# Causal cross-attention and a mixture of experts: mask and shift of the last two pairs taken in the score banks

## What was changed

In steps 1 and 2 of the last body (scores of pairs 30 and 31), TensorE first writes the mask of the pair into the score bank, as a product of the identity and the mask in bfloat16, and adds the scores on top. VectorE takes the maximum straight from the bank and subtracts it on the way from the bank to `probs`, for both halves; there is no separate addition of the mask, and no shift on GpSimd or of the upper half in `probs`. In step 1 GpSimd normalises both halves (before, VectorE had the upper one); in step 2 the division stays. The low parts of the gate and up weights are both split after that normalising on GpSimd, and the high parts on ScalarE stand between and behind the two exponentials.

```diff
@@ GpSimd, body
                     if not (last and s == 3):
-                        halves = (0,) if late else (0, 1)
-                        shift(pair + 1, (s + 1) % 2, halves)
-                        if last and s == 1:
-                            weight_low(0)
+                        halves = (0,) if last and s == 2 else (0, 1)
+                        if not late:
+                            shift(pair + 1, (s + 1) % 2)
                         if last and s == 2:
                             weight_low(2)
                         normalise(pair + 1, (s + 1) % 2, halves)
                         if last and s == 1:
+                            weight_low(0)
                             weight_low(1)
@@ TensorE, scores
-            def scores(pair, s):
+            def scores(pair, s, mask_too=False):
                 for half in range(2):
                     at_least(pe, masked, 2 * (pair - 1) + half + 1)
+                    if mask_too:
+                        nc.tensor.matmul(score_bank[half][:], ident_b[:],
+                                         maskb[:, bass.ds(pair, 1), :].to_broadcast([P, 8, SEQ]),
+                                         start=True, stop=False)
                     for b in range(2):
                         last = nc.tensor.matmul(score_bank[half][b * SEQ:(b + 1) * SEQ, :], ...
-                                                start=True, stop=True)
+                                                start=not mask_too, stop=True)
@@ TensorE, body
-                    late = last and s >= 2
+                    late = last and s == 3
-                        scores(pair + 1, (s + 1) % 4)
+                        scores(pair + 1, (s + 1) % 4, last and s >= 1)
-                    pe.wait_ge(probs_made, PAIRS * 2 - 4 + s - 1 if late else 2 * pair + 1)
+                    pe.wait_ge(probs_made, 2 * pair + 1)
@@ ScalarE, exponentials and body
-                if late and half == 1:
-                    act.wait_ge(shifted_late, late)
-                else:
-                    act.wait_ge(shifted, 2 * (PAIRS - 2) + late if late else 2 * pair + half + 1)
+                act.wait_ge(masked if late else shifted, 2 * pair + half + 1)
...
-                    if last and s == 1:
-                        weight_high(0)
-                    if last and s == 2:
-                        weight_high(2)
...
-                        if last and s in (1, 2) and j == 0:
-                            weight_high(2 * s - 1)
+                        if last and s in (1, 2) and j in (0, 2):
+                            weight_high(2 * s - 2 + j // 2)
@@ VectorE
-            def shift_upper(pair, buf):
-                heads = slice(8, 16)
-                dve.wait_ge(max_made, 2 * pair + 2)
-                sub(probs[:, buf, heads, :], probs[:, buf, heads, :],
-                    row_max[:, heads].unsqueeze(2).to_broadcast([P, 8, SEQ])).then_inc(shifted_late, 1)
+            def maximum_in_bank(pair, half):
+                heads = slice(8 * half, 8 * half + 8)
+                dve.wait_ge(scores_done, 2 * pair + half + 1)
+                nc.vector.tensor_reduce(row_max[:, heads], score_bank[half][:].rearrange("p (h k) -> p h k", k=SEQ),
+                                        AX_X, ALU.max).then_inc(max_made, 1)
+
+            def shift_from_bank(pair, buf, half):
+                heads = slice(8 * half, 8 * half + 8)
+                dve.wait_ge(max_made, 2 * pair + half + 1)
+                if half == 0:
+                    dve.wait_ge(pt_done, 2 * pair - 2)
+                sub(probs[:, buf, heads, :], score_bank[half][:].rearrange("p (h k) -> p h k", k=SEQ),
+                    row_max[:, heads].unsqueeze(2).to_broadcast([P, 8, SEQ])).then_inc(masked, 1)
@@ VectorE, body
                         for half in range(2):
+                            if late:
+                                maximum_in_bank(pair + 1, half)
+                                shift_from_bank(pair + 1, (s + 1) % 2, half)
+                                continue
                             mask_scores(pair + 1, (s + 1) % 2, half)
                             maximum(pair + 1, (s + 1) % 2, half)
-                    if late:
-                        shift_upper(pair + 1, (s + 1) % 2)
                     probs_t_low(pair, 0)
                     probs_t_low(pair, 1)
...
-                    if late:
+                    if late == 2:
                         normalise_upper(pair + 1, (s + 1) % 2)
```

More of the change, by code:

```diff
@@ L195, in xattn_moe_kernel @@
         scores_done, masked, max_made = sem("scores_done"), sem("masked"), sem("max_made")
-        shifted, shifted_late, exp_made = sem("shifted"), sem("shifted_late"), sem("exp_made")
+        shifted, exp_made = sem("shifted"), sem("exp_made")
         sum_made, inv_made = sem("sum_made"), sem("inv_made")
@@ L364, in deviation2, with shift @@
                                         rstd2[:, bass.ds(2 * group, 2), :], ALU.mult).then_inc(rstd2_made, 1)
-            def shift(pair, buf, halves=(0, 1)):
-                for half in halves:
+            def shift(pair, buf):
+                for half in range(2):
                     part = probs[:, buf, 8 * half:8 * half + 8, :]
@@ L646, in body @@
                     if late:
-                        pe.wait_ge(probs_late, s - 1)
+                        pe.wait_ge(probs_late, 1)
                     else:
@@ L1064, in maximum, with sums @@
                                         ).then_inc(max_made, 1)
-            def sums(pair, buf, late=0):
+            def sums(pair, buf):
                 for half in range(2):
@@ L1073, in sums @@
                 dve.wait_ge(sum_made, 2 * pair + 2)
[L1074 to L1078, removed]
-                nc.vector.reciprocal(inv[:], row_sum[:]).then_inc(inv_made, 1)
-            def shift_upper(pair, buf):
-                heads = slice(8, 16)
-                dve.wait_ge(max_made, 2 * pair + 2)
-                sub(probs[:, buf, heads, :], probs[:, buf, heads, :],
-                    row_max[:, heads].unsqueeze(2).to_broadcast([P, 8, SEQ])).then_inc(shifted_late, 1)
+                at_least(dve, probs_made, 2 * pair)
+                nc.vector.reciprocal(inv[:], row_sum[:]).then_inc(inv_made, 1)
+            def maximum_in_bank(pair, half):
[10 more added lines that the diff above has]
+                    row_max[:, heads].unsqueeze(2).to_broadcast([P, 8, SEQ])).then_inc(masked, 1)
             def normalise_upper(pair, buf):
@@ L1174, in body @@
                     if more:
-                        sums(pair + 1, (s + 1) % 2, late)
-                    if late:
+                        sums(pair + 1, (s + 1) % 2)
+                    if late == 2:
                         normalise_upper(pair + 1, (s + 1) % 2)
```

## The program it belongs to

```python
x = x + attention(layernorm(x), ctx, ctx)        # 16 heads of 64, below
x = x + experts(layernorm(x))                    # 16 experts, top 2, and a shared one

weights = einsum('bqhd,bkhd->bhqk', q, k) / sqrt(64)
weights = weights + reweight[:, None, None, :]   # 0 or -inf by the mask of the keys
weights = weights + triu(full(-inf), k=1)        # causal
out = softmax(weights) @ v                       # then @ Wo.T + bo

scores = sigmoid(x @ gate_w.T); topk_w, topk_idx = top_k(scores, 2)   # normalised, times 2.5
g, u = einsum('th,ehm->etm', x, w_gate), einsum('th,ehm->etm', x, w_up)
routed = einsum('te,eth->th', route, einsum('etm,emh->eth', silu(g) * u, w_down))
out = routed + silu(x @ ws_gate) * (x @ ws_up) @ ws_down
```

## Baseline

| what | value |
|---|---|
| time, median of 3 | 545.99 us (545.74 to 548.39) |
| profiled execution | 545.95 us |
| span of its trace | 544.2 us |
| granted TensorE clock, mean | 0.997 |
| busy: TensorE, VectorE, GpSimd, ScalarE | 94%, 81%, 66%, 61% |

### Its profile

How to read it: one execution, slowest core, us unless ns; L and a number is a source line. 1 busy time by engine, 2 the same in 40 slices (tenths; PEclk the granted TensorE clock), 3 DMA queues, 4 the chain that set the end, 5 groups by cost and what they waited for, 6 DMA issues and landing times.

```text
span 544.2 us, 11277 instructions
## 1 busy us (share of the span) xinstructions
PE 513.2 (94%) x3328; PEld 403.3 (74%) x3328; DVE 438.5 (81%) x990; ACT 334.2 (61%) x630; POOL 357.1 (66%) x350
## 2 busy tenths in 40 slices
PE   6989999999999999999999997897998989989986
PEld 4667788788788788788778775785776867768674
DVE  5699888888889789789789789849898678786854
ACT  3667666666666667667567576835674756647453
POOL 3546756755755766666656666537887877778784
PEclk9999999999999999999999998999999999999999
DMA  8141011011011011011010030022514225143251
GB/s 268 25 145 39 1 40 40 2 39 39 0 39 39 0 39 39 0 39 38 0 39 29 0 124 0 2 90 71 156 40 138 99 79 171 42 137 107 73 173 39
DMA packets 21000, 33.69 MB, mean 62 GB/s; under 512 B 3890, under 2 KB 8050, under 8 KB 20850
## 3 DMA queue, kind: packets, MB, share of 16 engines
q1 hardware_dynamic: 20080, 31.84, 18.7%
q10 hardware_dynamic: 898, 1.58, 0.9%
HBM read 31.04 MB, written 2.36 MB: 61 GB/s over the span
## 4 chain that ended last, share of the span: by engine, by line
PE 60%; POOL 12%; DVE 12%; issue 7%; ACT 5%; DMA 1%; POOLq 0%; ACTq 0%; DVEq 0%; SPq 0%
PE bank L480 12%; PE bank L481 11%; PE bank L482 11%; PE bank L521 10%; POOL keys L442 9%; PE bank L541 9%; PE bank L530 5%; POOL r_lo L447 2%; DVE keys L1256 2%; DVE r_lo L985 2%; ACT keys L937 1%; ACT r_hi L788 1%; DVE score L1215 1%; DMA keys<-in_wq 1%; ACT probs L856 1%
## 5 line engine op out<-in xcount | busy, mean ns | idle before, releaser
L442 POOL TENSOR_TENSOR keys<-keys 128x512 f32<-128x512 f32 x64 | 93.6, 1468 | 36.8 <-DVE keys L1256 34.7
L985 DVE TENSOR_TENSOR r_lo<-bank,r_hi 128x512 fp32r<-128x512 f32 (+1 forms) x135 | 84.4, 683 | 39.0 <-ACT r_hi L788 36.7
L379 POOL TENSOR_TENSOR probs<-probs,inv 128x512 f32<-128x512 f32 x62 | 64.4, 1060 | 71.7 <-DVE inv L1079 71.7
L788 ACT ACTIVATE r_hi<-bank 128x512 fp32r<-128x512 f32 (+1 forms) x135 | 70.1, 603 | 54.3 <-PE bank L541 54.3
L371 POOL TENSOR_TENSOR probs<-probs,row_max 128x512 f32<-128x512 f32 x62 | 64.7, 1044 | 41.5 <-DVE row_max L1063 41.5
L788 ACT ACTIVATE r_hi<-keys 128x512 fp32r<-128x512 f32 x64 | 40.3, 630 | 67.8 <-POOL keys L442 66.5
L480 PE MATMUL bank<-ct_hi,m_hi 128*128 128x256 f32 x256 | 76.0, 297 | 1.8 <-DVE m_lo L985 1.2
L788 ACT ACTIVATE keys<-bank 128x512 f32<-128x512 f32 x128 | 72.6, 590 | 7.8 <-PE bank L482 6.1
L480 PE MATMUL bank<-r_hi,b_hi 128*128 128x256 f32 x256 | 72.9, 285 | 0.1
L1256 DVE TENSOR_TENSOR keys<-bank,keys 128x512 f32<-128x512 f32 x64 | 43.9, 686 | 35.4 <-ACT keys L937 27.2
L481 PE MATMUL bank<-r_hi,b_lo 128*128 128x256 f32 x256 | 72.4, 283 | 0.0
(11 more groups left out here) (139 smaller groups left out, 1252.5 us busy)
## 6 DMA issues: line engine op xcount, KB each, us to landing
keys<-routes SPq DMA_DIRECT2D x128, 128.0 KB, 2.9
craw<-in_ctx SPq DMA_DIRECT2D x32, 128.0 KB, 2.8
ctr<-in_ctx_t SPq DMA_DIRECT2D x16, 128.0 KB, 2.3
xt<-in_x_t SPq DMA_DIRECT2D x16, 128.0 KB, 2.4
out_x<-craw SPq DMA_DIRECT2D x8, 256.0 KB, 2.8
xall<-in_x SPq DMA_DIRECT2D x1, 1536.0 KB, 6.9
keys<-in_w_gate SPq DMA_DIRECT2D x1, 576.0 KB, 3.4
keys<-in_wq SPq DMA_DIRECT2D x2, 256.0 KB, 4.0
```

The costliest lines, as they stand in the source:

```text
L379: nc.gpsimd.tensor_tensor(part, part, inv[:, 8 * half:8 * half + 8].unsqueeze(2).to_broadcast([P, 8, SEQ]), ALU.mult).then_inc(probs_made, 1)
L442: nc.gpsimd.tensor_tensor(at, at, ring[:, n, :], ALU.mult).then_inc(scaled, 1)
L788: copy = lambda dst, src: nc.scalar.activation(dst, src, ACT.Copy)
L985: sub = lambda dst, a, b: nc.vector.tensor_tensor(dst, a, b, ALU.subtract)
```

## A guess before measuring

The prediction took TensorE to bound attention and summed 2.8 (wait) + 1.35 (slow products) - 0.46 (step 2 mask products) - 0.3 (bank) = 3.4 us, giving 542.6 us, range 541.2 to 545.2.

## Measured

The kernel now needs 0.65% less time.

The changed kernel takes 543.03 us (median of 5, 542.85 to 543.60), the kernel before 546.16 us (median of 5, 545.74 to 548.39). The ratio is 0.9935, 95% interval 0.9913 to 0.9956: 3.1 us faster, against 3.4 us forecast. The span of the profiled execution fell from 544.2 to 541.2 us. The kernel before spreads more widely than the changed one; its trace is of an execution of 545.95 us, and what lengthens the longer ones is not known, as no trace of one is kept.

The account below looks back on a forecast made before the run.

Parts of the forecast that it names:

- the late pt_lo: Step 1, VectorE: five operations from 325.45 delay pt_lo to 331.20, 3.08 us of that in the upper shift beside GpSimd's split.
- The wait goes: Step 1, TensorE ahead of the product with the context: the 3.27 us wait goes, gaining 2.8 us after two mask products.
- The slow products go: Step 1, TensorE: the twelve products behind the wait fall from 2.93 to 1.58 us, gaining 1.35 us.
- The added work: Steps 1 and 2, TensorE: two mask products more in each, at 0.23 us apiece, costing 0.46 us per step.
- the price of the bank: Step 2: the turned attention waits up to 0.3 us for the bank, released only after maximum and shift.
- The feared delay: Step 3: packed GpSimd splits block VectorE's upper normalising, wait and slow clock return, giving 547.5 us; no separate chance given.
- The gain passed through: Behind step 2: the chain stays on TensorE until the expert stage, whose first routes and gates start earlier by as much.

## Looking back

### Why the prediction was right

**The main cause.** The kernel is 3.1 us faster (546.16 to 543.03 us) because no subtraction of the maximum with both inputs in SBUF, where `probs` and `row_max` lie, stands beside a running GpSimd operation any more. Before, VectorE's shift of the upper half (out of `probs`, back to `probs`) started at 328.20, 0.10 us behind GpSimd's split of the gate weights, and took 3.08 us instead of 0.69; pt_lo stood behind it in VectorE's program order, and TensorE idled 3.27 us. With the gate split alone moved away, all five VectorE operations kept, the shift took 0.69 us, the wait 0.88 us, and the kernel 543.59 us against 546.78. With mask and shift in the bank alone and the splits left in place, the kernel took 543.35 us; in step 1 its upper shift ended before the gate split began, and in step 2 a shift ran wholly inside a GpSimd split in 0.69 us. Each half of the change by itself removes the collision of step 1; the moved split alone leaves a smaller one in step 2 (1.35 us for 0.69), the bank leaves none. In the traces the change took away the wait of 3.27 us and 1.34 us of slow products behind it and added 1.44 us of work: 3.2 us.

The prediction gave two reasons for the late pt_lo at once: five VectorE operations ahead of it, and the long one among them. From the start of the first of them to the start of pt_lo it took 5.75 us before, 3.36 us with only the gate split moved, and 2.64 us after the change. The collision was 2.39 us of that and the fifth operation 0.72 us.

The Trainium skill, "SBUF — State Buffer", section "Who interferes with whom", says that a VectorE instruction with two SBUF inputs contends with a GpSimd instruction that reads SBUF, and one with at most one SBUF input, outside the two-port modes, does not. The traces agree: 3.08, 2.65 and 1.35 us with two such inputs behind a running GpSimd operation, 0.69 us out of the bank inside one.

**The wait goes.** The prediction said that pt_lo would start near 328.2 and the whole wait of 3.27 us vanish. It started at 328.42 in a trace that runs 0.33 us late, and TensorE did not wait.

**The slow products go.** The prediction took 2.93 - 1.58 = 1.35 us for the twelve products behind the wait, since the granted clock around them was 0.79, which it read as partly at 1.2 GHz. Over 332.5 to 335.5 us alone it was 0.50: all twelve ran at 1.2 GHz. They fell to 1.59 us, 1.34 us saved, and the stretch of 332 to 340 us shows a granted clock of 1.00. That the idle time caused it was then tested: with twelve products of no use put into the wait of the kernel before, 0.68 us of the 3.27 us stayed idle, the clock stayed at its full 2.4 GHz and the twelve took 1.6 us. That kernel still became 2.5 us slower (549.30 against 546.78 us), because the same collision then came one step later.

**The added work was sized too small, and the price of the bank too large.** The step that put a mask product at 0.23 us by the mean of a score product, 0.92 us for four, was short. A mask product takes 0.32 us on the chain, and the scores, now cut into two groups of four, 2 x 1.01 us where eight in a row took 1.87 us. One step thus costs 2.66 - 1.87 = 0.79 us more; against the real step 2 of before, whose scores started slowly and took 2.02 us, 2.67 - 2.02 = 0.65 us. Together 1.44 us. The 0.3 us forecast for the turned attention waiting on the bank, for which the prediction had no row, did not appear: with the mask products left out this wait was there, 0.38 us, and with them TensorE came to it late enough. Added work and waits together were forecast at 1.22 us and cost 1.44 us, which is nearly all of the difference between 3.4 us and the 3.16 us of the traces. That the sum came so close is in part luck: it had 0.33 us too little in step 1 and 0.11 us too much in step 2.

**The feared delay did not come.** GpSimd did the gate, up and down splits back to back, 333.25 to 340.61, 7.4 us, where about 8 us was forecast. VectorE's upper normalising, the one operation left in steps 1 and 2 that reads two SBUF inputs, was held a little, 1.01 us for 0.69. The last normalising of GpSimd ended at 342.07, and TensorE asked for it at 344.10: 2.0 us to spare, more than the prediction's "just before".

**The gain passed through.** Nothing behind step 2 gave it back: the first route was stored 2.83 us earlier, and the span ended 3.0 us earlier.

### What to carry to other kernels

When one VectorE operation takes several times its usual duration, look at what GpSimd was running at its start, and where its inputs lie, before counting operations; moving one GpSimd operation gave 2.4 of the 3.2 us here and cost no product, and reading from a bank gave all of it. Such a collision depends on tenths of a microsecond: after any speedup ahead of it, look for it one step later, as the kernel whose idle time was filled with products of no use showed by losing 2.5 us. Price a product that breaks a run of others by the whole stretch, not by the mean of the run it breaks.

### What the runs showed of the hardware

- The collision costs the rest of GpSimd's operation, not a share of speed: a shift started 0.10 us behind a 2.63 us split took 3.08 us, one 0.27 us behind a 2.38 us split 2.65 us, one 1.60 us into a 2.40 us split 1.35 us. That is each time about 0.55 us more than GpSimd still had to do (2.53, 2.11 and 0.80 us). It works the other way too: GpSimd's normalising of one half, 2.05 us for two in a row, took 1.55 us when VectorE's upper normalising had just started (332.08 against 332.04 in the kernel with only the gate split moved).
- The clock of TensorE was granted in full behind waits of 0.68, 0.88 and 1.32 us, and fell behind waits of 2.61 us (0.51 from 343.5 to 346.6 us) and 3.27 us (0.50 from 332.5 to 335.5 us), where twelve products took 2.93 us instead of 1.59, at 1.2 GHz. What lies between was not tried. The Trainium skill, "TensorE: Matmul & The Clock Gate", section "Part 1: The HAM clock gate (the "warmup" mystery)", says that the throttled clock is the default and that activity releases it. The kernel with the filled wait, where products of no use kept the clock at 2.4 GHz, agrees.
